# Shifting tokens by one inside the engines instead of by transfers, in a six-layer windowed transformer

## What was changed

1. Attention. `xs` and its transfers are gone. TensorE transposes the unshifted tile of `x`. ScalarE copies the lower 64 partitions (channels) of the transpose to columns `at..at+128` of `xT` and the upper 64 to columns `at+1..at+129`. `xT` now holds a whole sequence plus one column; column 0 of the upper half is set to zero once.
2. FFN. `xsf` and its transfers are gone. One product with the identity brings the lower 64 channels of the group's four tiles to PSUM, two products with the row-moving matrices `down` bring the upper 64. The statistics and the normalisation read this PSUM room (`XS`).
3. The kinds of results are spread over the three PSUM rooms in another way.
4. The order of the operations in a period is another one on TensorE, VectorE, ScalarE and GpSimd.

```diff
-        ROOM = {"S": 1, "V": 0, "QT": 0, "KT": 2, "K": 2, "PT": 1, "O": 1, "Q": 0, "OT": 2, "H1": 1, "H2": 2, "H0": 0, "XT": 3, "XN": 3, "Y": 4, "F": 4}
+        ROOM = {"S": 2, "V": 0, "QT": 2, "KT": 0, "K": 1, "PT": 2, "O": 2, "Q": 0, "OT": 2, "H2": 1, "H0": 1, "H1": 0, "XS": 1, "XT": 3, "XN": 3, "Y": 4, "F": 4}
...
@@ SyncE
-            def ffn_in(g):
-                if lives(g):
-                    sp.wait_ge(s["y_added"], SEQT * (g + 1))
-                    at_least(sp, s["xn_made"], g)
-                    shift_in(xsf, g, s["xsf_in"])
...
-            for n in PERIODS:
-                step, g = n % SEQT, n // SEQT
-                if step == 3:
-                    attention_in(g + 1)
-                    if g < 0:
-                        load_layer(0)
-                    ffn_in(g - 1)
+            load_layer(0)
+            for n in range(NT):
                 windows(n)
@@ GpSimd
+            nc.gpsimd.tensor_copy(down[:, 0, 1:P], ident[:, 0:P - 1]).then_inc(s["ready"], 1)
+            nc.gpsimd.tensor_copy(down[:, 1, 0:1], ident[:, P - 1:P]).then_inc(s["ready"], 1)
...
+                norms(n - 1)
+                if step == 3:
+                    deviations(g - 1)
+                scale(0, n - 1)
                 add(1, n - 1)
-                scale(0, n - 1)
                 scale(1, n - 1)
                 add(0, n)
-                if step == 2:
-                    deviations(g - 1)
-                norms(n)
@@ ScalarE
-                    at_least(act, s["q_made"], t - 1)
+                    at_least(act, s["q_made"], t - 2)
...
-                    nc.scalar.copy(xT[:, t % 2, :], tpose[:, 0:P]).then_inc(s["xT_copied"], 1)
+                    at, half = t % SEQT * P, D // 2
+                    nc.scalar.copy(xT[0:half, at:at + P], tpose[0:half, 0:P]).then_inc(s["xT_copied"], 1)
+                    nc.scalar.copy(xT[half:D, at + 1:at + 1 + P], tpose[half:D, 0:P]).then_inc(s["xT_copied"], 1)
@@ TensorE
-                        pe.wait_ge(s["xs_in"], XSHIFT * (t // SEQT + 1))
+                        at_least(pe, s["x_done"], t // SEQT - BATCH + 1)
                     out = take("XT", t)
-                    nc.tensor.transpose(out[:, 0:P], xs[:, t % SEQT, :], ident[:, :]).then_inc(s["x_turned"], 1)
+                    nc.tensor.transpose(out[:, 0:P], x[:, t % TILES, :], ident[:, :]).then_inc(s["x_turned"], 1)
...
+            def shift(g):
+                if lives(g):
+                    pe.wait_ge(s["y_added"], SEQT * (g + 1))
+                    at, half = g % BATCH * SEQT, D // 2
+                    out = take("XS", g)[:, 0, :].rearrange("p (t d) -> p t d", d=D)
+                    nc.tensor.matmul(out[:, :, 0:half], ident[:, :], x[:, at:at + SEQT, 0:half], start=True, stop=True,
+                                     skip_group_check=True)
+                    nc.tensor.matmul(out[:, :, half:D], down[:, 0, :], x[:, at:at + SEQT, half:D], start=True, stop=False,
+                                     skip_group_check=True)
+                    nc.tensor.matmul(out[:, 1:SEQT, half:D], down[:, 1, :], x[:, at:at + SEQT - 1, half:D], start=False, stop=True,
+                                     skip_group_check=True).then_inc(s["shifted"], 1)
...
                 if step == 0:
                     hidden(g - 2, 0)
-                project_out(n - 3)
+                turn_x(n + 1)
+                scores(n - 2)
                 if step == 0:
                     hidden(g - 2, 1)
+                project("K", n)
+                project_out(n - 3)
+                turn_qk(0, n - 1)
+                project("V", n)
+                turn_p(n - 2)
+                turn_qk(1, n - 1)
+                if step == 2:
+                    shift(g - 1)
+                if step == 0:
                     hidden(g - 2, 2)
-                project("V", n)
-                turn_x(n + 1)
-                turn_p(n - 2)
-                turn_qk(0, n - 1)
+                attend(n - 2)
                 if step == 3:
                     turn_xn(g - 1)
-                attend(n - 2)
-                turn_qk(1, n - 1)
                 project("Q", n + 1)
                 turn_o(n - 2)
+                if step == 2:
+                    project_ffn(g - 2)
@@ VectorE
-                    dve.wait_ge(s["xsf_in"], XSHIFT * (g + 1))
+                    dve.wait_ge(s["shifted"], g + 1)
...
                 rotate(0, n)
-                take_max(n - 2)
                 if step == 3:
                     normalise(g - 1)
-                take_scores(n - 2)
-                rotate(1, n)
+                if step == 0:
+                    gate(g - 2, 0)
                 if step == 3:
                     add_ffn(g - 2)
-                if step == 0:
-                    gate(g - 2, 0)
-                add_y(n - 3)
+                take_max(n - 2)
+                take_scores(n - 2)
                 if step == 0:
                     gate(g - 2, 1)
-                    gate(g - 2, 2)
+                sum_squares(1, n)
+                sum_squares(0, n)
+                rotate(1, n)
+                add_y(n - 3)
                 sum_probs(n - 2)
                 invert(n - 2)
-                sum_squares(0, n)
                 take_attended(n - 2)
+                if step == 0:
+                    gate(g - 2, 2)
                 if step == 2:
                     statistics(g - 1)
-                sum_squares(1, n)
```

More of the change, by code:

```diff
@@ L35 @@
 NEWTON = 3
-READY = 3 + 2 * 2 * WT + 2
+READY = 4 + 2 * 2 * WT + 4
 def at_least(eng, sem, count):
@@ L68, in local_layers @@
         bias = sb("bias", [P, 2, PAIRS, W2], BF16)
-        xs = sb("xs", [P, SEQT, D])
-        xsf = sb("xsf", [P, SEQT, D])
-        xT = sb("xT", [P, 2, P])
+        down = sb("down", [P, 2, P])
+        xT = sb("xT", [P, SEQ + 1])
         squares = sb("squares", [P, 2, INNER])
@@ L102, in local_layers @@
         yps = ctx.enter_context(nc.psum_tensor("yps", [P, 512], F32))
-        names = ("cleared loaded ready weights xs_in xsf_in placed0 placed1 tail0 tail1 x_turned xT_copied "
+        names = ("cleared loaded ready weights placed0 placed1 tail0 tail1 x_turned xT_copied "
                  "q_made q_squared q_rotated q_added q_summed q_roped q_turned qT_copied "
@@ L108, in local_layers @@
                  "o_turned oT_copied y_made y_added stats_made b2_added var_made var_eps rstd_made ropes_made "
-                 "xn_made xn_turned xnT_copied h_made gelu_made h_ready f_made x_done").split()
+                 "xn_made xn_turned xnT_copied shifted h_made gelu_made h_ready f_made x_done").split()
         s = {n: ctx.enter_context(nc.semaphore("l_" + n)) for n in names}
         placed, tail = (s["placed0"], s["placed1"]), (s["tail0"], s["tail1"])
-        PLACED, TAIL, XSHIFT, LOADS = 14 * 16, 2 * 16, 3 * 16, 11 * 16
-        CLEARED = 4
-        ROOM = {"S": 1, "V": 0, "QT": 0, "KT": 2, "K": 2, "PT": 1, "O": 1, "Q": 0, "OT": 2, "H1": 1, "H2": 2, "H0": 0, "XT": 3, "XN": 3, "Y": 4, "F": 4}
+        PLACED, TAIL, LOADS = 14 * 16, 2 * 16, 11 * 16
+        CLEARED = 3
+        ROOM = {"S": 2, "V": 0, "QT": 2, "KT": 0, "K": 1, "PT": 2, "O": 2, "Q": 0, "OT": 2, "H2": 1, "H0": 1, "H1": 0, "XS": 1, "XT": 3, "XN": 3, "Y": 4, "F": 4}
         FREED = {"Q": ("q_rotated",), "K": ("k_rotated",), "V": ("v_copied",), "QT": ("qT_copied",),
                  "KT": ("kT_copied",), "S": ("scores_taken",), "PT": ("p_copied",), "O": ("o_copied",), "OT": ("oT_copied",),
-                 "H": ("gelu_made", "h_ready"), "XT": ("xT_copied",), "XN": ("xnT_copied",), "Y": ("y_added",),
+                 "H": ("gelu_made", "h_ready"), "XT": ("xT_copied",), "XN": ("xnT_copied",), "XS": ("xn_made",), "Y": ("y_added",),
                  "F": ("x_done",)}
@@ L152, in load_layer @@
                     sp.dma_start(dst, src).then_inc(s["weights"], 16)
[L154 to L160, removed]
-                if lives(g):
-                    at_least(sp, s["x_done"], g - BATCH + 1)
-                    at_least(sp, s["x_turned"], SEQT * g)
-                    shift_in(xs, g, s["xs_in"])
-            def ffn_in(g):
-                if lives(g):
-                    sp.wait_ge(s["y_added"], SEQT * (g + 1))
-                    at_least(sp, s["xn_made"], g)
-                    shift_in(xsf, g, s["xsf_in"])
             def windows(t):
@@ L188, in _ @@
             sp.wait_ge(s["cleared"], CLEARED)
-            for n in PERIODS:
-                step, g = n % SEQT, n // SEQT
-                if step == 3:
-                    attention_in(g + 1)
-                    if g < 0:
-                        load_layer(0)
-                    ffn_in(g - 1)
+            load_layer(0)
+            for n in range(NT):
                 windows(n)
-                if n >= 0 and n % (SEQT * BATCH) == 10 and n // (SEQT * BATCH) + 1 < DEPTH:
+                if n % (SEQT * BATCH) == 10 and n // (SEQT * BATCH) + 1 < DEPTH:
                     load_layer(n // (SEQT * BATCH) + 1)
@@ L203, in _ @@
```

(44 more changed lines are left out.)

## The program it belongs to

```python
DIM, DEPTH, HEADS, DIM_HEAD, WINDOW = 128, 6, 16, 64, 32
def shift_tokens(t):
    a, s = jnp.split(t, 2, -1)
    s = jnp.pad(s, ((0, 0), (1, 0), (0, 0)))[:, :-1]
    return jnp.concatenate([a, s], -1)

def attn_layer(x, Wqkv, qs, ksc, Wo):
    q, k, v = heads of (x @ Wqkv); q, k = l2norm(q) * qs, l2norm(k) * ksc
    q, k = q, k with rotary cos, sin and scale
    out = local_attention(q, k, v)      # windows of 32, each looks at itself and the one before
    return out @ Wo

def ffn_layer(x, g, bln, W1, b1, W2, b2):
    xn = (x - mu) / jnp.sqrt(var + 1e-05) * g + bln      # mu, var over the 128 channels
    a, gate = jnp.split(xn @ W1 + b1, 2, -1)
    return a * jax.nn.gelu(gate, approximate=False) @ W2 + b2

for i in range(DEPTH):
    x = attn_layer(shift_tokens(x), ...) + x
    x = ffn_layer(shift_tokens(x), ...) + x
```

## Baseline

| what | value |
|---|---|
| time, median of 3 runs | 3286.9 us (3286.65 to 3301.44) |
| the profiled execution | 3307.22 us, span 3305.4 us |
| PE busy | 2136.7 us (65%) |
| DVE busy | 1507.0 us (46%) |
| POOL busy | 1395.0 us (42%) |
| ACT busy | 1256.3 us (38%) |
| mean granted clock of TensorE | 0.843 |
| first and last `stats` instruction of the layers (one set per group) | start at 782.1 and 3277.8 us |

### One profiled run, no edit

The page is one execution under the profiler, slowest core; times in us unless marked ns, Lnnn a source line. Parts: engine busy times, 40 slices in busy tenths (PEclk is TensorE's granted clock), DMA queues, the critical chain, the costliest instruction groups (busy, mean ns, idle before and its releaser), DMA issues. The chain is left out here.

```text
span 3305.4 us, 84537 instructions
## 1 busy us (share of the span) xinstructions
PE 2136.7 (65%) x35763; PEld 1453.0 (44%) x35859; DVE 1507.0 (46%) x2246; ACT 1256.3 (38%) x1602; POOL 1395.0 (42%) x2271
## 2 busy tenths in 40 slices
PE   4776777486486557555864685557556855686565
PEld 1444444254354345344643464445344633454444
DVE  3333333464455444544553455436445544555442
ACT  2544555143244324333432343234223432343332
POOL 1333333464345344444443454436434544454441
PEclk7989998797798779778987898788778977898787
DMA  3999999221221113111212221131112221221111
GB/s 108 250 239 245 261 291 253 68 63 44 74 56 41 35 46 84 37 45 46 55 38 67 52 51 37 44 80 45 40 40 53 55 64 41 52 55 36 41 43 30
DMA packets 209830, 273.13 MB, mean 83 GB/s; under 512 B 81412, under 2 KB 92336, under 8 KB 208688
## 3 DMA queue, kind: packets, MB, share of 16 engines
q1 hardware_dynamic: 174640, 200.61, 22.8%
q10 hardware_dynamic: 34816, 67.12, 9.0%
HBM read 86.08 MB, written 68.29 MB: 47 GB/s over the span
## 5 line engine op out<-in xcount | busy, mean ns | idle before, releaser
L503 PE MATMUL yps<-wo,oT 128*128 128x128 f32 x1536 | 227.9, 311 | 746.6 <-DVE x L664 745.5
L245 POOL TENSOR_TENSOR roped<-turned 128x512 f32<-128x512 f32 x384 | 478.4, 1267 | 365.2 <-PE ring L442 360.3
L432 PE MATMUL ring<-wqkv,xT 128*128 128x512 f32 x1152 | 582.3, 630 | 35.2 <-DVE turned L572 27.0
L503 PEld LDWEIGHTS yps<-wo,oT 128*128 128x128 f32 x1536 | 221.6, 225 | 799.4 <-issue 797.8
L572 DVE TENSOR_TENSOR turned<-ring,ropes 128x1024 f32<-128x1024 f32 x384 | 452.2, 1220 | 259.3 <-ACT squares L310 168.8
L310 ACT ACTIVATE squares<-ring 128x1024 f32<-128x1024 f32 x192 | 196.5, 1024 | 979.6 <-DVE ss L581 668.8
L280 POOL TENSOR_TENSOR roped<-roped,rnorm 128x1024 f32<-128x1024 f32 x192 | 361.6, 1906 | 0.0
L286 POOL TENSOR_TENSOR rstd<-meanvar,eps 128x4 f32<-128x4 f32 x24 | 4.8, 201 | 806.5 <-DVE meanvar L639 806.5
L632 DVE BATCH_NORM_STATS2 stats<-xsf 128x6 f32<-128x128 f32 x96 | 20.9, 282 | 707.1 <-DMA xsf<-x 707.1
L979 POOL TENSOR_SCALAR less<-less,lowest 128x512 f32<-128x512 f32 x256 | 174.4, 692 | 389.8 <-DVE lowest L957 389.8
L957 DVE CUSTOM_DVE_ANT_0 less<-ps_b,shifted 128x512 f32<-128x512 f32 x256 | 166.7, 689 | 367.2 <-DMA shifted<-scratch_w 262.1
(11 more groups left out here) (112 smaller groups left out, 3593.7 us busy)
## 6 DMA issues: line engine op xcount, KB each, us to landing
vwin<-v SPq DMA_DIRECT2D x1536, 64.0 KB, 2.0
scratch_w<-wrows SPq DMA_DIRECT2D x128, 513.0 KB, 13.6
shifted<-scratch_w ACTq DMA_DIRECT2D x128, 512.0 KB, 13.5
wqkv<-in_l_wqkv SPq DMA_DIRECT2D x6, 1536.0 KB
xs<-x SPq DMA_DIRECT2D x24, 128.0 KB
wo<-in_l_wo SPq DMA_DIRECT2D x24, 128.0 KB
xsf<-x SPq DMA_DIRECT2D x24, 128.0 KB
xs<-x SPq DMA_DIRECT2D x24, 127.0 KB
```

The source lines that it names most:

```text
L245: nc.gpsimd.tensor_tensor(halves[2][:, :, side, :], halves[0][:, :, side, :], halves[1][:, :, 1 - side, :], ALU.add).then_inc(s[name + "_a ...
L432: last = nc.tensor.matmul(out[:, half, :], xT[:, t % 2, :], wqkv[:, layer_of(t), at + half * 512:at + (half + 1) * 512], start=True, stop= ...
L503: last = nc.tensor.matmul(out[:, 0:D], oT[:, j, :], wo[:, layer_of(t), j, :], start=j == 0, stop=j == PAIRS - 1)
```

## A guess before measuring

TensorE was taken to bound the layers: a group of 108.5 us less its 34.1 us wait is 74.4, taken as 75.5 with the added work; 24 x (108.5 - 75.5) = 792 us off 3287 gives 2495 us, range 2400 to 2620.

## Timing with the edit

Change in run time: -22.4%.

The kernel after takes 2556.37 us (median of 4 runs, 2546.05 to 2562.16). The ratio to before is 0.7765, 95% interval 0.7731 to 0.7800. In a second comparison it was 0.7744 (0.7714 to 0.7775). The mean granted clock rose from 0.843 to 0.952.

A forecast was written before the change was run, and what follows sets the result against it.

The forecast's parts named there:

- the wait was made by SyncE's list: VectorE's FFN statistics wait 28.51 us for the copy of x, as SyncE first finishes placing v and the attention's copy.
- TensorE's own work then sets the pace: Without the wait, TensorE's own work, 69 us per group, is the floor, sinking a little as slow-clock stops go.
- the wait that goes: TensorE's wait behind VectorE, once per group: 34.1 us off a group of 108.5 us, leaving 74.4 us.
- what the change adds: Shift products (about 1 us), their wait for VectorE's additions and a tighter chain: group at 75.5 us, not 74.4.
- the crowded room: PSUM room 2 holds five results in turn, a reader after each, making the chain tighter; no size of its own.
- The way to the slower side: Each period waits for a chain through all engines: 27.5 us, not 19; about 3330 us in all; chance of slower 0.02.

## Review

### Why the prediction was right, and where its sum was off

The forecast was 2495 us with a range of 2400 to 2620, and the kernel took 2556 us. The main cause of the gain is that the copy of x for the FFN's shift is gone. VectorE waited for it once per group of four tiles, 30 us each time, and every other engine stood behind VectorE: TensorE waited 745.5 us over 23 groups for VectorE's addition, which frees the bank of the outputs, and this wait is gone. With this copy alone put back into the new kernel, VectorE waited 22.2 us per group again and the time rose from 2556 to 3124 us. The prediction had this cause.

**That the wait was made by SyncE's list: right, and shown.** The prediction said that SyncE, in order, first issued the placing of v and the attention's copy. Before the statistics the old timeline has 10.3 us of placing, 8.1 us of the attention's copy, 8.0 us of the FFN's and 2.0 us until it landed. In the old kernel with nothing changed but the copies' place in the list (one step earlier, ahead of the placing of v, and the FFN's first), the wait fell from 30 to 5.4 us per group and the time from 3271 to 2696 us. So most of the gain, 575 of the 731 us, needed no new way of shifting, only another place for the same transfers.

**That TensorE's own work then sets the pace: right.** From the first to the last statistics, 23 groups, its work is 1597.15 / 23 = 69.4 us per group before and 69.4 us after, in a group of 78.4 us. The prediction expected the work to sink a little, as the slow clock behind each stop goes. It stayed, as far as one can tell: two profiles of the kernel after differ by 0.6 us (69.4 and 68.8 us), and the three products of the shift added 1.35 us, where the prediction had estimated about 1. That the slow clock had a price is shown by the runs that stop: with the FFN's copy put back, TensorE's work was 70.4 us per group without these products, some 2.3 us more. In the old trace the granted clock is 0.62 on average in the first 17 us of the stop and 0.50 behind it, the lower of the two levels, 1.2 GHz, and sixteen products behind the stop took 3.75 us instead of 1.95. The Trainium skill, Perfetto Trace Analysis, section Matmul Optimizations, says that the engine scales its power with utilization, so that matmuls should run back to back; the trace agrees.

**The terms that were mis-sized: the wait that goes, and what the change adds.** The sum took TensorE's wait of 34.1 us off a group of 108.5 us and added 1.1 us for everything new, which gave 75.5 us; the group took 78.4. The 34.1 us are the mean of 18 waits in the middle of the run, while the 108.5 us are the mean of all 23 groups. Over those 23 groups TensorE waited 745.5 us in 22 waits, 32.4 us per group; this is 1.7 of the missing 2.9 us. The other 1.2 us are the added term: TensorE's other idle time grew from 6.7 to 9.0 us per group, 2.3 us and not 1.1. In all, 24 groups were to give 792 us and gave 747 between the two profiled spans, and 17 us more are the distances of these two executions from their medians; together that is the 61 us by which the sum missed.

In the middle of the run one sees which small waits grew. The largest part is a wait that the kernel before doesn't have: the scores use the PSUM room that the transposed attended values have just left, so TensorE waits for ScalarE's copy of those, 40.3 us in 17.9 groups, 2.3 us each. The wait for ScalarE's copy of v grew from 11.2 us in 18.4 groups to 26.2 us in 17.9, 0.6 to 1.5 us each, and the pauses that the profile puts down to nothing stayed at 4.5 us. The prediction named the crowded room as a danger and gave it too little. With the rooms and orders of before, and both shifts new, the wait for the transposed attended values was absent.

**What the sum didn't see: the new orders have a gain and a price of their own.** It took all of TensorE's old wait as one thing, the copy's. With both shifts new but the old orders and rooms, 4.2 us per group of it stayed, since the FFN's output product and the attention's share one bank and VectorE's addition between them came late; that kernel took 2593 us. The new orders remove this wait, and their rooms bring the one above. With the old orders and rooms and only the FFN's output product moved to the end of step 2 and its addition to the start of step 3, the kernel took 2460 us, beside 2540 for the kernel after on the same chip. So the new orders hold one good move, and the rest of them, with the new rooms, costs 80 us (ratios to before of 0.7508 and 0.7744, with intervals of 0.003 to either side). Which part of the rest costs how much wasn't measured apart.

**The way to the slower side** (a chain through one room at 27.5 us per period) didn't come: the chain exists, but costs TensorE 2.3 us per group, and not the 8.5 us in each of a group's four periods, 34 us, that this way needed.

### What to carry to other kernels

When an engine waits tens of microseconds for a small transfer, look at what the issuing engine's list has in front of it before looking at the transfer: moving six transfers ahead of sixteen gave 575 of the 3271 us here. Don't take for granted that the waits of two transfers in one list add: put back singly into the kernel after, the two copies cost 23.5 and 17.0 us per group, while both together cost 27.6 us in the old orders. And after the large wait is gone, look at the banks that two results share: a stop of 4.2 us cost 6.4 us per group here, with the slow clock behind it.

### What the hardware showed that was not expected

A transfer of 0.8 KB (one partition, three rows of 64 elements) took 6.53 us to issue, where the two large ones ahead of it took 0.67 and 0.78 us. The old trace by stretch shows what went on meanwhile; the last two columns are the share of the 16 DMA engines and GB/s:

```profile
1541.50:1543.00 1.50, 0.00 (x0) 0.00 (x0) 0.00 (x0) 0.00 (x0) 0.00 (x0) 1.00 0.25 55
1543.00:1547.90 4.90, 0.00 (x0) 0.00 (x0) 0.00 (x0) 0.00 (x0) 0.00 (x0) 0.71 0.08 18
```

A share of 0.08 is about one engine of sixteen (0.06), at 18 GB/s. The copy issued just before moves 127 partitions by one down, 127 KB, which at 18 GB/s takes 7 us. The Trainium skill, DMA: Bandwidth & Descriptors, section Why a DMA increments its semaphore by 16 and not by 1, says that a transfer is spread over the largest number of engines up to 16 that divides its slowest dimension, and names 127 partitions as a case of one engine. The trace agrees. That the small transfer's issue waited for this copy is read from the times, and wasn't tried by another order or another shape; both copies of each group showed it (median 6.53 and 6.54 us).

Within the runs of 128 small products for scores and attended values, TensorE sometimes paused with nothing that the profile names; in the fastest kernel, from 1000 to 2400 us, the products for the attended values had 24 such pauses, 51.3 us in all and up to 4.8 us. It does so in every kernel measured here; what causes it stays open.
